# The first three near rows of B spread from the SBUF tile by three loads, instead of through DRAM as a pair and a single, in a Mamba-and-experts layer on eight cores

## The edit

Rows 0, 1 and 2 of the near part are no longer read from `bc_near` in DRAM. Three loads read them from `bcT` in SBUF, each from the one partition where its row stands, 128 times 2 KB, to the 128 partitions of a buffer of `Bb`. They wait for the copy to `bcT` and not for the store. The store to DRAM stays, and stays ahead of them in SP's list; all other rows still come from DRAM.

Since a row is now a load by itself, there are seven near loads instead of six: rows 0, 1, 2, 5, then 7 and 8, 11 and 12, 15. The buffers still alternate (`ROWS` stays 2, and `row_buffer` works out to g % 2), so row 2 now goes to the buffer of row 0 and waits for VectorE's use of row 0, row 5 waits for GpSimd's use of row 1, and rows 7 and 8 wait for its use of row 2. From there on the buffers change parity but wait for the same uses as before. SP's other steps move by one load number, and stand between the same loads as before. The copy of chunk 2 to `bcT` also waits until the three loads have landed (`rows_read`). `PE_ROWS` is empty, so what hangs on it makes no instruction.

```diff
+PE_ROWS = ()
+NEAR_SINGLE, NEAR_SBUF = 3, 3
...
     "sp": {
         0: [("store", 0)],
-        6: [("store", 1), ("tail", 0), ("tail", 1), ("store", 2)],
-        14: [("store", 3)],
-        15: [("c", 0), ...
+        7: [("store", 1), ("tail", 0), ("tail", 1), ("store", 2)],
+        15: [("store", 3)],
+        16: [("c", 0), ...
...
-            if part != "far" and last[0] == part and last[1] + last[2] == n and last[2] == 1:
+            if part != "far" and not (part == "near" and n <= NEAR_SINGLE) and last[0] == part and last[1] + last[2] == n and last[2] == 1:
                 loads[-1] = (part, last[1], 2)
...
+        row_buffer = []
+        for part, n, count in loads:
+            free = range(2 if part == "own" else ROWS)
+            row_buffer.append(min(free, key=lambda i: max([g for g, j in enumerate(row_buffer) if j == i], default=i - ROWS)))
...
+        def loads_before(g):
+            return [i for i in range(g) if row_buffer[i] == row_buffer[g]]
...
+        def rows_read(eng):
...
+            if NEAR_SBUF:
+                for i in range(ROWS):
+                    eng.wait_ge(row_loaded[i], 16 * sum(row_buffer[g] == i for g, load in enumerate(loads)
+                                                             if load[0] == "near" and load[1] < NEAR_SBUF))
...
             def load_row(g):
                 part, n, count = loads[g]
                 a, b = span(part)
-                for c in chunks(part):
-                    sp.wait_ge(bc_stored[c], 16)
-                if g >= ROWS:
-                    before, first, rows_before = loads[g - ROWS]
+                if part == "near" and n < NEAR_SBUF:
+                    sp.wait_ge(br_copied[0], 1)
+                else:
+                    for c in chunks(part):
+                        sp.wait_ge(bc_stored[c], 16)
+                if loads_before(g):
+                    before, first, rows_before = loads[loads_before(g)[-1]]
                     for k in range(first, first + rows_before):
                         sp.wait_ge(*input_of(last_unit((before, k))))
-                if count == 1:
+                if part == "near" and n < NEAR_SBUF:
+                    src = bcT[n:n + 1, 0, :].unsqueeze(1).broadcast_to([1, P, CH])
+                elif count == 1:
                     src = bc_rows[part][n:n + 1, :]
...
-                sp.dma_start(Bb[:, g % ROWS, 0:count * (b - a)], src.partition_broadcast(P)).then_inc(row_loaded[g % ROWS], 16)
+                sp.dma_start(rows_in(row_buffer[g])[:, 0:count * (b - a)], src if part == "near" and n < NEAR_SBUF else src.partition_broadcast(P)).then_inc(row_loaded[row_buffer[g]], 16)
...
             def copy_br(c):
...
+                if c == 2:
+                    rows_read(act)
```

More of the change, by code:

```diff
@@ L210, in build @@
         bdT, boT = bT[:, 0], bT[:, 1]
+        pick = sb("pick", [2 * N, len(PE_ROWS), P]) if PE_ROWS else None
         half_b = sb("half_b", [DH * 2 * N, DH], BF16)
@@ L448, in groups @@
             return seen
-        diag_groups, row_groups = groups(True), groups(False)
+        diag_groups = groups(True)
+        row_groups = [g for g in groups(False) if g not in [("near", n) for n in PE_ROWS]]
         act_groups = [g for g in diag_groups if g[1] in DIAG_ACT[g[0]]]
@@ L498, in place @@
             early = {("head", 1): (6, 7), ("turn", 1): (2, 4), ("turn", 2): (6, 8), ("bias", 0): (4, 5), ("conv", 0): (4 + h, 5 + h), ("bt", 0): (2, 3), ("br", 0): (3, 4)}
-            if (step, c) in early:
+            if step == "row" and c == 0:
+                a, b = 3, 4
+            elif (step, c) in early:
                 a, b = early[step, c]
@@ L503, in place @@
             else:
-                a = 1 if step == "br" else h
+                a = 1 if step in ("br", "row") else h
                 b = a + 1
@@ L518, in read @@
                     "z": (sums_made.sem, sums_made.after(c, h + 1)) if (c, h) in R_Z else (delta_made.sem, delta_made.after(c, h + 1)), "br": (br_copied[c], 1),
-                    "bt": (bt_copied[c], 1), "ut": (ut_copied[c], 1)}[step]
+                    "bt": (bt_copied[c], 1), "ut": (ut_copied[c], 1)}[step] if step != "row" else input_of(c)
         pe_jobs = [job for q in sorted(STEPS["pe"]) for job in STEPS["pe"][q] if job[0] != "fill"]
@@ L584, in load_row @@
                     src = bc_rows[part][n:n + 2, :].rearrange("(o r) t -> o (r t)", o=1)
-                sp.dma_start(Bb[:, g % ROWS, 0:count * (b - a)], src.partition_broadcast(P)).then_inc(row_loaded[g % ROWS], 16)
+                if row_buffer[g] >= 2 and not loads_before(g):
+                    for j in range(2):
+                        sp.wait_ge(normed[row_buffer[g] - 1][j], len(tiles_in(row_buffer[g] - 1, j)[0]))
+                sp.dma_start(rows_in(row_buffer[g])[:, 0:count * (b - a)], src if part == "near" and n < NEAR_SBUF else src.partition_broadcast(P)).then_inc(row_loaded[row_buffer[g]], 16)
             def load_c(n):
@@ L1078, in split_bias, with make_picks @@
                 v.tensor_tensor(b_parts[:, :, 2], b_rem[:], b_parts[:, :, 1], ALU.subtract).then_inc(bias_split, 1)
+            def make_picks():
+                dve.wait_ge(ident_made, 2)
+                for i, n in enumerate(PE_ROWS):
+                    v.tensor_copy(pick[:, i], ident[0:2 * N, n:n + 1].broadcast_to([2 * N, P])).then_inc(consts_made, 1)
             def make_constants():
@@ L1110, in front @@
                     split_bias()
+                if step == "pick":
+                    make_picks()
                 if step == "delta":
@@ L1130, in make_input @@
                     dve.wait_ge(u_made[c], DH)
-                row_there(dve, (part, n))
+                if part == "near" and n in PE_ROWS:
+                    dve.wait_ge(row_mm, PE_ROWS.index(n) + 1)
+                    row = result("row", n, 0)
+                else:
+                    row_there(dve, (part, n))
+                    row = row_of((part, n))
                 if q >= RING:
                     dve.wait_ge(used, q - RING + 1)
-                row = row_of((part, n))
                 if part == "far":
@@ L1407, in project_br, with spread_row @@
                 last.then_inc(br_mm.sem, 1)
+            def spread_row(n):
+                place_free(pe, "row", n, 0)
+                warm("row", n, 0)
+                pe.wait_ge(consts_made, 5 + len(PE_ROWS))
+                pe.wait_ge(br_copied[0], 1)
+                t.matmul(result("row", n, 0), pick[:, PE_ROWS.index(n)], bcT[:, 0], start=True, stop=True).then_inc(row_mm, 1)
             def turn_bt(c):
@@ L1448, in front @@
                     project_z(c, h)
+                if step == "row":
+                    spread_row(c)
                 if step == "bt":
```

15 lines of the change are left out of this document (11 added, 4 removed).

## The computation

```python
# attention part: a selective state space (D = 256 channels, N = STATE = 16)
xc    = silu(causal_conv4(layernorm(x)) + conv_b)
delta = softplus(xc @ Wd.T + bd)
Bm    = xc @ Wb.T            # [tokens, 16]
Cm    = xc @ Wc.T            # [tokens, 16]
A     = -exp(log_a)
for t in tokens:             # h: [256, 16]
    h = exp(A * delta[t]) * h + (delta[t] * xc[t])[:, None] * Bm[t][None, :]
    y[t] = (h * Cm[t]).sum(-1)
x = x + (y * sigmoid(xn @ Wg.T + bg)) @ Wo.T + bo
# then a mixture of 8 experts (top 2, sigmoid scores) plus a shared expert, added to x
```

## Baseline

| | us |
|---|---|
| time, median of 3 runs | 219.19 (217.88 to 220.58) |
| time of the profiled execution | 219.55 |
| its span, slowest core (core 5) | 217.8 |
| spans of the 8 cores | 214.9 to 217.8 |

### Profiler output for the unedited kernel

The page is one execution under the profiler, slowest core; times in us unless marked ns, Lnnn a source line. Parts: engine busy times, 40 slices in busy tenths (PEclk is TensorE's granted clock), DMA queues, the critical chain, the costliest instruction groups (busy, mean ns, idle before and its releaser), DMA issues.

```text
span 217.8 us, 3571 instructions; the slowest of 8 cores (214.9 to 217.8 us)
## 1 busy us (share of the span) xinstructions
PE 192.0 (88%) x1164; PEld 138.4 (64%) x1164; DVE 177.8 (82%) x353; ACT 165.4 (76%) x282; POOL 108.9 (50%) x71
## 2 busy tenths in 40 slices
PE   8969886987897998999979998999968869999992
PEld 2434323834843963467779868999956558966671
DVE  2695778999999999789888799999989635568883
ACT  2549789797976989979996799999992045398850
POOL 1220408284953099399999959999970000000000
PEclk9999998899999999999999999999999999999999
DMA  4938060899798253742225831344000000000002
GB/s 132 318 66 121 12 144 10 126 121 169 134 229 158 100 102 118 138 108 87 88 53 122 248 115 47 108 119 103 19 0 0 0 3 0 0 0 3 2 0 96
DMA packets 9442, 19.17 MB, mean 88 GB/s; under 512 B 1232, under 2 KB 3792, under 8 KB 9424
## 3 DMA queue, kind: packets, MB, share of 16 engines
q1 hardware_dynamic: 7552, 15.25, 27.3%
q0 software_dynamic: 1152, 3.15, 9.8%
q10 hardware_dynamic: 720, 0.55, 0.9%
HBM read 21.31 MB, written 0.79 MB: 101 GB/s over the span
## 4 chain that ended last, share of the span: by engine, by line
PE 51%; DVE 22%; issue 10%; POOL 5%; ACT 5%; DMA 4%; DVEq 0%; ACTq 0%; POOLq 0%; SPq 0%
PE banks L1475 18%; PE banks L1618 5%; DVE ring L1150 4%; PE banks L1631 4%; DVE ring L1147 4%; PE banks L1509 4%; PE banks L1396 4%; PE banks L1336 3%; PE banks L1608 3%; PE banks L1601 2%; DMA xin<-x 2%; PE banks L1514 2%; POOL ring L683 2%; DMA Bb<-bc_far 2%; DVE R L1038 2%
## 5 line engine op out<-in xcount | busy, mean ns | idle before, releaser
L1475 PEld LDWEIGHTS banks<-diag,uT 128*128 128x128 f32 x512 | 59.4, 192 | 8.1 <-DVE ring L1150 4.7
L1475 PE MATMUL banks<-diag,uT 128*128 128x128 f32 x512 | 61.6, 277 | 2.9 <-DVE ring L1150 2.2
L1150 DVE SCALAR_TENSOR_TENSOR ring<-banks,ring 128x1024 f32<-128x1024 f32 x32 | 37.9, 1221 | 7.3 <-POOL ring L683 4.2
L683 POOL TENSOR_TENSOR ring<-u,Bb 128x1024 f32<-128x1024 f32 x14 | 32.9, 2370 | 10.8 <-DMA Bb<-bc_far 10.7
L1165 DVE TENSOR_TENSOR_SCAN xin<-ring,h_first,banks 128x512 f32<-128x512 f32 (+1 forms) x20 | 23.1, 1207 | 0.9 <-ACT ring L887 0.6
L1147 DVE SCALAR_TENSOR_TENSOR ring<-banks,ring 128x512 f32<-128x512 f32 x32 | 20.5, 682 | 1.0 <-POOL ring L686 0.9
L883 ACT ACTIVATE banks<-R,negA 128x1024 f32<-128x1024 f32 x16 | 17.6, 1114 | 2.4 <-DVE ring L1150 1.3
L887 ACT ACTIVATE ring<-delta_own,negA 128x512 f32<-128x512 f32 x28 | 18.6, 724 | 0.0
L1396 PE MATMUL banks<-xc,wf 128*128 128x512 f32 x32 | 17.5, 674 | 0.0
L659 POOL TENSOR_TENSOR u<-delta,xc 128x512 f32<-128x512 f32 x6 | 7.6, 1270 | 19.6 <-DVE delta L1022 19.6
L883 ACT ACTIVATE ring<-R,negA 128x1024 f32<-128x1024 f32 x16 | 17.3, 1137 | 0.0
(11 more groups left out here) (167 smaller groups left out, 366.0 us busy)
## 6 DMA issues: line engine op xcount, KB each, us to landing
Bb<-bc_far SPq DMA_DIRECT2D x8, 512.0 KB, 4.5
xc<-bc_own SPq DMA_DIRECT2D x12, 256.0 KB, 5.9
wuT<-w_up POOLq DMA_DIRECT2D x4, 384.0 KB, 8.9
wdT<-w_down POOLq DMA_DIRECT2D x4, 384.0 KB, 10.9
Bb<-bc_near SPq DMA_DIRECT2D x3, 512.0 KB, 7.0
xin<-x SPq DMA_DIRECT2D x2, 512.0 KB, 9.1
more_c<-bc_own SPq DMA_DIRECT2D x4, 256.0 KB, 6.8
xpT<-w_tail SPq DMA_DIRECT2D x1, 776.0 KB, 7.9
```

Source lines behind the costliest of these rows:

```text
L683: g.tensor_tensor(sum_in_sbuf(q), u[:, h, a:b], row, ALU.mult).then_inc(input_pool, 1)
L1150: last = v.scalar_tensor_tensor(out=drop, in0=keep, scalar=1.0, in1=drop, op0=ALU.mult, op1=ALU.mult, accum_out=acc[:, 1, h, n:n + 1])
L1475: last = t.matmul(sum_in_psum(q)[:, col:col + P], uT[:, a // P + k, i * P:(i + 1) * P], diag[:, d % DIAGS, k * P:(k + 1) * P], start=True, ...
```

## A guess before measuring

No engine was taken to bound the whole kernel. From the profiled 219.55 us, plus 18.2 for the late reduction of unit 2, minus 0.4 given back, came 237.35; 0.36 less for the median gave 237.0 us, stated range 218 to 246.

## On the chip

Slower: a run takes 8.5% more time than it did.

The changed kernel takes 237.43 us (median of 10, 236.29 to 239.47), the kernel before beside it 219.1 us. The ratio is 1.0846, with a 95% interval of 1.0802 to 1.0891: slower by 8.5%, against a forecast of 237.0 us. The profiled execution took 239.47 us, 2.0 us above that median.

What follows compares the result with a forecast made beforehand.

Steps and rivals of the forecast that it cites:

- Nothing waits for the rows now: Near rows 0, 1, 2: they land 0.2, 2.5 and 3.2 us ahead of their users, so earlier loads gain nothing.
- The split and the new order of buffers cost nothing: Extra load and changed buffer parity: row 2 lands 0.7 us late for GpSimd, but hidden, so cost 0.
- One partition passes what one engine passes: Reads of rows 0 to 2 from SBUF: 8.9 to 11.4 us a row, 10 taken; chance 0.72.
- When a row starts and lands: SBUF loads: data start 2.0 us after issue, rows drain in turn, landing adds 0.4 us; unit 2's reduction 18.2 us later.
- What comes behind it: After unit 2's reduction: VectorE is busy nearly throughout until 80 us, so only 0.4 us of idle time is given back.

Runs made afterwards that it cites:

- e2: The changed kernel with rows 0, 1 and 2 as three single loads from DRAM instead of SBUF: 219.52 us, ratio 1.0002 to the kernel before.
- e3: The changed kernel with each of the three loads reading partitions 0 to 15, 8 times each, instead of one 128 times: 219.66 us, ratio 0.9978 to before.
- e1: Separate kernel that only moves data, spreading 256 KB from different sources: 4.5 us from one DRAM row, 11.1 us from one SBUF partition.
- e10: Separate data-movement kernel reading two partitions, 64 times each: 12.4 us for partitions 0 and 1, 12.2 for 0 and 32, 6.7 for 0 and 4.
- e4: The changed kernel with only row 0 from its SBUF partition, rows 1 and 2 single loads from DRAM: 223.92 us, ratio 1.0193 to the kernel before.
- e5: The changed kernel with rows 0 and 1 from their SBUF partitions, row 2 from DRAM: 230.97 us, ratio 1.0582 to the kernel before.
- e7: The kernel before with ScalarE's copy BT of chunk 0 moved ahead of unit 1: 220.67 us, ratio 1.0102 to the kernel before.

## Afterwards

### Why the prediction came out as it did

**Nothing waits for the rows now: held.** e2 and e3 land within 0.2% of before, and taking the store's wait away brought nothing in e3.

**The split and the new order of buffers cost nothing: held**, with the 0.74 us of e2 against 0.7.

**One partition passes what one engine passes: the size held.** e3 and e1 single out the source; e10 says which partitions share it. 10 us a row was taken; the rows come 9.6 and 9.0 to 10.4 us apart. The reason given, that sixteen engines can hardly get more out of one place than one of them carries, was a guess, and its good size is partly luck: in e10 one engine with a source to itself carries 24 GB/s (48 for two), and two on a shared way only 12 each. The limit is the way into SBUF, and it happens to be near one engine's rate.

**When a row starts and lands.** Row 0 landed 11.9 us after its issue, 12.4 were forecast. Its data start 1.2 us after the issue (the packets begin near 25.7), not 2.0 as with the load from DRAM. With the shorter rows this makes the reduction of unit 2 16.6 us later instead of 18.2: this term was 1.6 us too large.

**What comes behind it: this step failed.** 0.4 us was to be given back; 1.7 us more came, on the mean of the cores, and on cores 0 and 1 some 5. The prediction took the rows behind unit 2 as they are before, and so put TensorE's clock at nothing. But TensorE stands idle around the end of the wait and goes on at half clock: 0.8 us of the 1.7 lie between units 2 and 7, where VectorE now waits for ScalarE and TensorE. The other 1.0 us are the slower far rows on two cores of that execution, whose cause is not settled. The prediction also missed that rows 7 and 8 come late: it gave them their 8.6 us of lead from the state before, but VectorE now does its convolution in the shadow of the wait, so GpSimd comes to unit 7 sooner after unit 2 and the lead is 5 to 6 us against a load of 6.5. That cost GpSimd 1.1 to 1.9 us on five cores and VectorE nothing. e4 and e5 show no surplus in sum (170.84 and 170.99), though the stretch from unit 2 to unit 7 is 0.4 us longer in e5 too.

The total, 237.0 against 237.43, is thus nearer than its terms: 1.6 us too much ahead of unit 2 and 2.1 us too little behind it. That they nearly cancel is luck.

### What to carry to other kernels

A spread out of SBUF is only as wide as its source: ask how many separate ways into SBUF the source's partitions use, not how many bytes or engines the load has; the detour through DRAM took 1.7 + 4.6 us and was faster than 11. A slow load also delays everything behind it on its queue, so price it at the place where its followers are wanted; the same load cost 1.4 us at row 2 alone and 7 to 8 us when it was added as row 1. A long wait can also cost behind its end, where TensorE went on at half clock. And before a wait is removed, see whether anyone stands at its end: here the rows were early by 0.2 to 3.2 us.

### What the runs showed of the hardware that was not expected

- Reading one DRAM row 128 times is no narrow place: 4.5 us for 256 KB in e1, 11.1 from one SBUF partition.
- Two narrow loads from separate places on two queues overlap little (18.3 us for both, 20.7 when the place is shared), while a load from DRAM on another queue passes a narrow one unhindered (3.8 us). A load behind a narrow one on the same queue waits for all of it (11.2 us).
- A shift of a few us set VectorE and GpSimd against each other: in e7 the same convolution took 4.48 us instead of 2.33 on one core, and the input of unit 0 3.4 instead of 1.2 on three, while GpSimd's two multiplications took 5.1 to 5.9 us instead of 4.67.
- TensorE's granted clock stood at the lower level when it went on after its wait in the changed kernel: the same four products took 3.78 us instead of 1.98.
